# First gathers of a graph attention kernel taken from x instead of the score table

**Profile.** One profiled execution on the slowest core, in us unless ns is written; L12 is line 12 of the kernel. 1 busy time (PEld: TensorE's weight loads), 2 busy tenths in 40 slices (PEclk: granted clock), 3 DMA queues, 4 the chain that ended last, 5 costly groups with the idle time before them and its releaser, 6 DMA issues.

```text
span 4275.9 us, 61506 instructions
## 1 busy us (share of the span) xinstructions
PE 3039.4 (71%) x15384; PEld 2714.2 (63%) x15385; DVE 2447.9 (57%) x5289; ACT 592.7 (14%) x1493; POOL 3160.3 (74%) x3300
## 2 busy tenths in 40 slices
PE   4666666666666666666678878778778778878784
PEld 3666666666666566566667767667666667766663
DVE  6555555555555555555675555555555555555555
ACT  0000000000000000000121111111111111111111
POOL 7777777777777777777457777777777777777775
PEclk6555555555555555555576666766666666676765
DMA  5222222222222222222033333333333233333221
GB/s 141 41 42 41 41 41 40 41 41 40 42 40 41 41 41 41 40 41 41 15 70 67 65 67 67 64 67 67 64 67 67 64 67 67 64 67 67 64 62 23
DMA packets 402729, 232.19 MB, mean 54 GB/s; under 512 B 291875, under 2 KB 349956, under 8 KB 402053
## 3 DMA queue, kind: packets, MB, share of 16 engines
q0 software_dynamic: 103168, 107.50, 15.1%
q1 hardware_dynamic: 296694, 119.26, 10.9%
q10 hardware_dynamic: 2446, 1.76, 0.2%
HBM read 222.94 MB, written 5.30 MB: 53 GB/s over the span
## 4 chain that ended last, share of the span: by engine, by line
POOL 72%; issue 23%; DVE 2%; PE 1%; DMA 0%; ACT 0%; DVEq 0%; SPq 0%; POOLq 0%
POOL zring L472 72%; PE ps L774 0%; DVE arena L1269 0%; PE ps L715 0%; DVE small L1152 0%; DVE hh L899 0%; DMA big<-in_x_dram 0%; PE ps L879 0%; DVE small L1151 0%; POOL arena L486 0%; DVE arena L1132 0%; POOL arena L517 0%; DVEq L327 0%; DVE arena L1198 0%; DVE arena L1163 0%
## 5 line engine op out<-in xcount | busy, mean ns | idle before, releaser
L472 POOL DMA_INDIRECT zring<-xtab,srcT x1612 | 1539.7, 955 | 500.8 <-issue 491.2
L472 POOL DMA_INDIRECT zring<-htab,srcT x1612 | 1528.1, 948 | 512.0 <-issue 491.3
L715 PE MATMUL ps<-arena,big 128*128 128x32 f32 x3232 | 622.8, 362 | 234.7 <-DVE accB L1023 135.6
L715 PEld LDWEIGHTS ps<-arena,big 128*128 128x128 f32 x3232 | 600.7, 286 | 273.5 <-issue 273.5
L715 PE MATMUL ps<-arena,zring 128*65 128x32 f32 x3232 | 395.5, 297 | 340.1 <-issue 237.1
L735 PE MATMUL ps<-ident,arena 128*128 128x2 f32 x1616 | 377.2, 355 | 355.5 <-DVE arena L995 355.5
L715 PEld LDWEIGHTS ps<-arena,zring 128*65 128x65 f32 x3232 | 370.9, 229 | 397.0 <-issue 397.0
L735 PEld LDWEIGHTS ps<-ident,arena 128*128 128x128 f32 x1616 | 359.9, 328 | 382.5 <-DVE arena L995 335.5
L993 DVE TENSOR_TENSOR_SCAN ps<-neg,arena,ps 128x512 f32<-128x512 bf16 x402 | 518.0, 1289 | 52.5 <-issue 16.7
L995 DVE TENSOR_TENSOR_SCAN arena<-neg,ps 128x512 f32<-128x512 bf16 x404 | 493.1, 1220 | 13.8
L699 PEld LDWEIGHTS ps<-drop,pick 128*128 128x128 f32 x1616 | 374.0, 301 | 173.6 <-issue 173.6
(11 more groups left out here) (170 smaller groups left out, 2593.8 us busy)
## 6 DMA issues: line engine op xcount, KB each, us to landing
neg<-negd SPq DMA_DIRECT2D x808, 64.0 KB, 2.6
big<-in_edge_attr_dram SPq DMA_DIRECT2D x202, 128.0 KB, 2.7
zring<-xtab,srcT POOLq DMA_INDIRECT x1612, 2.5
zring<-htab,srcT POOLq DMA_INDIRECT x1612, 2.5
arena<-in_edge_attr_dram SPq DMA_DIRECT2D x200, 128.0 KB
big<-sdd SPq DMA_DIRECT2D x1, 3136.0 KB, 11.4
htab<-hh SPq DMA_DIRECT2D x7, 224.0 KB, 2.4
big<-in_x_dram SPq DMA_DIRECT2D x1, 1372.0 KB
```

Of the source, the lines that this page charges most:

```text
L472: g.indirect_dma_start(zz[k % NZ][:, s, 0:w], None, tab[:, :], bass.IndirectOffsetOnAxis(ap=srcT[:, k * SPC + s:k * SPC + s + 1], axis=0)) ...
L715: last = pe.matmul(bank(5 + s % 2, 0, NW)[0:rows_, :], lhs[b][:, s, 0:rows_], oh[s2][:, s, 0:NW], start=s < 2, stop=s >= SPC - 2)
```

**Old kernel.**

- time, median of 3 runs: 4271.43 us (4269.62 to 4271.99)
- profiled execution: its own time, and its span: 4277.75 us, 4275.9 us
- busy: TensorE, VectorE, ScalarE, GpSimd: 3039.4, 2447.9, 592.7, 3160.3 us
- chain that ended last: GpSimd 72%, issue 23%, VectorE 2%, TensorE 1%
- gathers from `xtab`: 1,612, mean, sum: 955 ns, 1539.7 us
- gathers from `htab` (second layer): 1,612, mean, sum: 948 ns, 1528.1 us

**Task.**

```python
h_trans = features @ W_att_w.T + W_att_b
s_src, s_dst = h_trans @ a1, h_trans @ a2
e = leaky_relu((s_src[src] + s_dst[dst] + bias) * scaling, 0.2)      # scaling = 1/8, bias 5 for type 0
exp_e = exp(e - segment_max(e, dst)[dst])
alpha = exp_e / (segment_sum(exp_e, dst)[dst] + 1e-09)
h_neigh = segment_sum((features @ W1.T + b1)[src] * alpha[:, None], dst)
h1 = leaky_relu(features + h_neigh + (features * h_neigh) @ W2.T + b2, 0.2)
x1 = layernorm(x + h1)
# second layer: eh = edge_attr @ Wfcr.T; h = x1 @ Wfc.T; softmax of eh per destination and feature,
# agg = segment_sum(alpha * (h[src] + eh), dst); out = layernorm(x1 + relu(agg + h @ loop_W))
```

**Patch.** The source rows are loaded ahead of x on the sync queue, and the four attention weights move to ScalarE's queue. VectorE converts the source rows first, so that the source table is made before the scores. The first eight chunks of the first layer are gathered from x itself (64 columns); the ones beside them in the ring are written once, and VectorE works out the source score of those chunks from the gathered rows (a product, a reduction and two small operations per chunk). The chunks after them come from `xtab` as before. VectorE takes GpSimd's product for the destination scores, and its scratch for the source product moves from the ring to `acc[0]`. ScalarE clears both arrays of totals, the second after the score table is built.

```diff
@@ -179,6 +180,8 @@
         pe_ = sb("pe_", [P, 2 * SPC])
         junk = carve(SPC * NW)
         eb = carve(CH)
+        zv = carve(SPC * D).rearrange("p (s c) -> p s c", c=D)
+        ss_row = carve(SPC)
 
         at[0] = 0
 
...
@@ -224,7 +227,7 @@
         rows_src = hh[:, :, :].rearrange("p a b -> p (a b)")[:, NT * XW:NT * XW + BLK * P].bitcast(i32).rearrange(
             "p (b j) -> p b j", j=P)
         XG = 25
-        xv = zring[:, 0:XG * D].rearrange("p (t c) -> p t c", c=D)
+        xv = acc[0][:, 0:XG * D].rearrange("p (t c) -> p t c", c=D)
         xvd = big[:, NT * D:2 * NT * D].rearrange("p (t c) -> p t c", c=D)
         vsd = sb("vsd", [P, 2, D + 1])
         v_const = sb("v_const", [P, 2])
...
@@ -346,9 +347,8 @@
                 sp.dma_start(rows_[rest:rest + 1, nb, 0:E % P],
                              arr[(whole + rest) * P:E].rearrange("(q j) -> q j", q=1)).then_inc(done, 16)
 
-            for view, w in ((wAtt[:, 0:D], Watt), (wa[:, 0:1], a[0:D, :]), (wa[:, 1:2], a[D:2 * D, :]),
-                            (wAtt[:, D:D + 1], batt.rearrange("(o i) -> o i", i=1))):
-                sp.dma_start(view, w).then_inc(s_watt, 16)
+            sp.wait_ge(s_const, 1)
+            tiles_of(rows_src, src, s_rsrc)
 
             sp.wait_ge(s_xpad, 1)
             full = N // NT
...
@@ -357,7 +357,6 @@
             sp.dma_start(xp[full:full + 1, 0:N - full * NT, :],
                          x[full * NT:N, :].rearrange("(p t) c -> p t c", p=1)).then_inc(s_xp, 16)
             sp.wait_ge(s_const, 2)
-            tiles_of(rows_src, src, s_rsrc)
             tiles_of(rows_dst, dst, s_rdst)
 
             sp.wait_ge(s_xones, 1)
...
@@ -453,19 +452,14 @@
             g.affine_select(out=ident[:, :], in_=ident[:, :], compare_op=ALU.not_equal, fill=1.0,
                             base=0, pattern=[[-1, P]], channel_multiplier=1).then_inc(s_const, 1)
             g.iota(iota_i[:, :], pattern=[[1, P]], base=0, channel_multiplier=0).then_inc(s_const, 1)
-            for t, value in ((ones[:, :], 1.0), (tiny[:, :], 1e-30), (WRd[:, :], 0.0), (bndM[:, :], -BIG), (neg[0][:, CH:CH + 1], 0.0),
+            for t, value in ((ones[:, :], 1.0), (zring.rearrange("p (s c) -> p s c", c=XW)[:, :, D:D + 1], 1.0), (zero[:, :], 0.0), (tiny[:, :], 1e-30), (WRd[:, :], 0.0), (bndM[:, :], -BIG), (neg[0][:, CH:CH + 1], 0.0),
                              (neg[1][:, CH:CH + 1], 0.0), (neg[2][:, CH:CH + 1], 0.0), (neg[3][:, CH:CH + 1], 0.0), (W1b[:, :], 0.0), (xs[:, NT - 1, :], 0.0),
                              (W2d[:, :], 0.0), (WHd[:, :], 0.0), (WLd[:, :], 0.0)):
                 g.memset(t, value).then_inc(s_const, 1)
             g.memset(xtb[:, :, D:D + 1], 1.0).then_inc(s_xones, 1)
-            g.memset(acc[1][:, :], 0.0).then_inc(s_clear, 1)
-            g.wait_ge(s_xp, 48)
-            g.wait_ge(s_vs, 1)
-            g.tensor_tensor(xvd, xp, vsd[:, 1:2, 0:D].to_broadcast([P, NT, D]), ALU.mult).then_inc(s_xd, 1)
-            g.memset(acc[0][:, :], 0.0).then_inc(s_clear, 1)
-
-            def gather(L, tab, zz, w, freed):
-                for k in range(NCH):
+
+            def gather(L, first, last, tab, zz, w, freed):
+                for k in range(first, last):
                     if k >= NZ:
                         g.wait_ge(freed, k - NZ + 1)
                     for s in whole_slots(k // UNROLL, k):
...
@@ -474,8 +468,9 @@
                                              ).then_inc(L[f"z_loaded_{k % NZ}"], 16)
 
             g.wait_ge(s_srcT, 1)
+            gather(layers[0], 0, NZ, x, z0, D, layers[0]["sum_done"])
             g.wait_ge(s_xtd, 32)
-            gather(layers[0], xtab, z0, XW, layers[0]["sum_done"])
+            gather(layers[0], NZ, NCH, xtab, z0, XW, layers[0]["sum_done"])
 
             def merge(L, t, rows_):
 
...
@@ -529,6 +524,9 @@
         @block.scalar
         def _(act):
 
+            for view, w in ((wAtt[:, 0:D], Watt), (wa[:, 0:1], a[0:D, :]), (wa[:, 1:2], a[D:2 * D, :]),
+                            (wAtt[:, D:D + 1], batt.rearrange("(o i) -> o i", i=1))):
+                act.dma_start(view, w).then_inc(s_watt, 16)
             for view, w in ((wW1, W1), (wW2[:, 0:D], W2), (wW2[:, D:P], W2), (wWfc[:, 0:D], Wfc), (wWfc[:, D:P], Wfc),
                             (wWfcr[:, 0:D], Wfcr), (wWfcr[:, D:P], Wfcr), (loopS[:, :], loopW),
                             (b2b[:, :], b2.rearrange("(i o) -> i o", i=1).to_broadcast([P, D]))):
...
@@ -544,6 +542,10 @@
             full = (NT - 1) * P
             act.dma_start(xs[:, 0:NT - 1, :], x[0:full, :].rearrange("(t p) c -> p t c", p=P)).then_inc(s_x, 16)
             act.dma_start(xs[0:N - full, NT - 1, :], x[full:N, :]).then_inc(s_x, 16)
+
+            act.activation(acc[1][:, :], zero[:, :].to_broadcast([P, ACCW]), ACT.Copy).then_inc(s_clear, 1)
+            act.wait_ge(s_xtb, 2)
+            act.activation(acc[0][:, :], zero[:, :].to_broadcast([P, ACCW]), ACT.Copy).then_inc(s_clear, 1)
 
             def exp_fac(L, m, u, lag):
                 k, s4, n4, _, _ = lagged(m, u, lag)
...
@@ -886,18 +888,14 @@
             dve.memset(xp[96:P, N % NT:NT, :], 0.0).then_inc(s_xpad, 1)
             dve.memset(sdst[:, NPAD:ACCW], 0.0)
 
+            dve.wait_ge(s_rsrc, 48)
+            chain(dve.tensor_copy(rowf, rows_src))
+            dve.sem_inc(s_rowf, 1)
+            dve.memset(rows_src[:, BLK - 1, :], 1).then_inc(s_pads, 1)
+
             dve.wait_ge(s_vsp, 1)
             chain(dve.tensor_copy(vsd[:, :, :], bank(7, 0, 2 * D + 2).rearrange("p (v c) -> p v c", v=2)))
             chain(dve.tensor_scalar(v_const[:, :], vsd[:, :, D], 0.125, None, ALU.mult))
-            dve.sem_inc(s_vs, 1)
-
-            dve.wait_ge(s_xp, 48)
-            for t in range(0, NT, XG):
-                n = min(XG, NT - t)
-                chain(dve.tensor_tensor(xv[:, 0:n, :], xp[:, t:t + n, :], vsd[:, 0:1, 0:D].to_broadcast([P, n, D]), ALU.mult))
-                chain(dve.tensor_reduce(node_sum[:, 0, t:t + n], xv[:, 0:n, :], AX.X, ALU.add))
-                dve.tensor_scalar(xtb[:, t:t + n, D + 1], node_sum[:, 0, t:t + n], 0.125, v_const[:, 0:1],
-                                  ALU.mult, ALU.add).then_inc(s_xtb, 1)
             dve.wait_ge(s_const, NCONST)
             dve.tensor_copy(iota[:, :], iota_i[:, :])
             for h in range(2):
...
@@ -910,20 +908,23 @@
                 return [t.rearrange("p (t h) -> p h t", h=2)[:, h, :] for h in range(2)]
 
 
-            dve.wait_ge(s_rsrc, 48)
-            chain(dve.tensor_copy(rowf, rows_src))
-            dve.sem_inc(s_rowf, 1)
-            dve.memset(rows_src[:, BLK - 1, :], 1).then_inc(s_pads, 1)
-
-            dve.wait_ge(s_xd, 1)
-            chain(dve.tensor_reduce(node_sum[:, 1, :], xvd, AX.X, ALU.add))
-            dve.tensor_scalar(sd_nodes[:, :], node_sum[:, 1, :], 0.125, v_const[:, 1:2], ALU.mult, ALU.add).then_inc(s_sdn, 1)
-
             dve.wait_ge(s_rowT, 1)
             for h in range(2):
                 last = dve.tensor_copy(halves(srcT)[h], ps[:, h * HT:(h + 1) * HT])
             chain(last)
             dve.sem_inc(s_srcT, 1)
+
+            dve.wait_ge(s_xp, 48)
+            chain(dve.tensor_tensor(xvd, xp, bank(7, D + 1, 2 * D + 1).unsqueeze(1).to_broadcast([P, NT, D]), ALU.mult))
+            chain(dve.tensor_reduce(node_sum[:, 1, :], xvd, AX.X, ALU.add))
+            chain(dve.tensor_scalar(sd_nodes[:, :], node_sum[:, 1, :], 0.125, v_const[:, 1:2], ALU.mult, ALU.add))
+            for t in range(0, NT, XG):
+                n = min(XG, NT - t)
+                chain(dve.tensor_tensor(xv[:, 0:n, :], xp[:, t:t + n, :], bank(7, 0, D).unsqueeze(1).to_broadcast([P, n, D]), ALU.mult))
+                chain(dve.tensor_reduce(node_sum[:, 0, t:t + n], xv[:, 0:n, :], AX.X, ALU.add))
+                dve.tensor_scalar(xtb[:, t:t + n, D + 1], node_sum[:, 0, t:t + n], 0.125, v_const[:, 0:1],
+                                  ALU.mult, ALU.add).then_inc(s_xtb, 1)
+            dve.sem_inc(s_sdn, 1)
 
             dve.wait_ge(s_wT, 1)
             dve.tensor_copy(W1b[0:D, 0:D], bank(6, 0, D)[0:D, :])
...
@@ -1047,7 +1048,13 @@
                 if live(m, k):
                     dve.wait_ge(L[f"z_loaded_{z8}"], n8 * (16 * SPC) + 16 * len(whole_slots(m, k)))
                     dve.wait_ge(s_sdst_edge, (k + 1) * SPC)
-                    dve.tensor_tensor(ts[:, sl], us[:, sl], z0[z8][:, :, D + 1], ALU.add).then_inc(s_score_part, 1)
+                    if isinstance(k, int) and k < NZ:
+                        chain(dve.tensor_tensor(zv, z0[z8][:, :, 0:D], vsd[:, 0:1, 0:D].to_broadcast([P, SPC, D]), ALU.mult))
+                        chain(dve.tensor_reduce(ss_row, zv, AX.X, ALU.add))
+                        chain(dve.tensor_scalar(ss_row, ss_row, 0.125, v_const[:, 0:1], ALU.mult, ALU.add))
+                        dve.tensor_tensor(ts[:, sl], us[:, sl], ss_row, ALU.add).then_inc(s_score_part, 1)
+                    else:
```

(8 more changed lines are left out.)

**After the run.** Change in run time: -0.51%.

The changed kernel takes 4249.4 us (median of 6 runs, 4248.27 to 4252.06), the kernel before 4271.52 us beside it (6 runs, 4269.62 to 4273.01). The ratio is 0.9949, with a 95% interval of 0.994 to 0.9959: 22.1 us faster, with 17.5 to 25.6 us inside the interval.

The account below looks back on a forecast made before the run. The prediction took GpSimd's 1,612 row gathers per layer to pace the kernel, the first gather setting the end. From 4271.52 us, 21 to 22 us of earlier start less 1 us of slower gathers gave 4251 us, range 4245 to 4258.

Parts of the forecast that it names:

- the prediction's first step: GpSimd's gathers, layer 0: the first gather's moment sets the end, which moves as much unless the ring of eight chunks fills.
- the time of the first gather: Start of layer 0 on GpSimd: first gather near 14 us, perhaps 13, instead of 35.55; 21 to 22 us gained.
- The sum: Source rows to first gather: flag about 1 us, issues about 4, landing 2, cast to gather 7.1; near 14 us.
- 21 to 22 us of start: First gather on GpSimd: gain claimed from starting without the score table, 21 to 22 us.
- 1 us of slower gathers: Gathers running beside the loads: 1 us added to the time because the loads slow them.
- The ring: Eight-chunk ring, layer 0: first sums near 86 us, ninth chunk's gathers at 94 us, so no stall, though not by much.
- written terms, 56, 27 and 8 us: VectorE, layer 0: tables about 56 us, 27 us to the first chunk's addition, 8 us new work; first sums near 86.
- feared 29 us of slow gathers beside the loads: Early gathers while loads fill queues: 20 at 2.39 us instead of 0.95 lose 29 us, about 4279 us; slower chance 0.02.

Follow-up runs that it names:

- second comparison: The changed kernel, unedited, timed and traced again beside the kernel before: 4250.18 us against 4270.79, ratio 0.9951.

**Why the prediction was right, and where it was off.**

**The main cause.** Most of the 22.1 us (20.6 in a second comparison) comes from the first of GpSimd's gathers, which starts 16.2 to 17.9 us earlier (35.55 and 36.38 us in two traces of the kernel before, 19.34 and 18.47 in two of the changed one). From there on GpSimd issues its 1,612 gathers of the first layer without a pause, one in about 1.25 us, so that all that follows is moved by as much. It is shown by the wait put back alone: with the changed kernel's first gather held until the score table was stored, at 39.49 us, the time was that of the kernel before (ratio 0.9999, 0.9989 to 1.0009). That the moment of the first gather sets the end was the prediction's first step, and it holds: over five traces of altered kernels the first gather moved by 25.9 us and the span by 25.8.

**How the gain divides.** The clears and the product taken off GpSimd, alone, brought the first gather to 30.05 us and 7.0 us of time: VectorE's small operation took 0.25 us instead of 9.12 and its product 1.75 instead of 5.46, where in the kernel before both had ended only when GpSimd was done. The rest of the earlier start, some 11 us, comes from the source table made first together with the dropped wait for the score table. The two need each other: with the new order and the wait kept, the score table was late and the first gather came at 39.49 us, later than in the kernel before. The Trainium skill ("SBUF — State Buffer", section "Who interferes with whom") says that VectorE and GpSimd share a pair of SBUF ports as an exclusive lock, so that the later one blocks until the other is done. The trace agrees: VectorE's small operation of 9.12 us ended at 26.03, beside the end of GpSimd's second clear at 25.98. The product behind it ended at 26.03 too; whether it waited for GpSimd or only for the operation ahead of it isn't shown. The lines of the kernel before:

```profile
16.91 9.12 DVE L899 TENSOR_SCALAR hh<-node_sum,v_const 128x25 f32<-128x25 f32 x1
20.56 5.42 POOL L465 MEMSET accA<- 128x6400 f32 x1
20.57 5.46 DVE L897 TENSOR_TENSOR zring<-big,vsd 128x1536 f32<-128x1536 f32 x1
```

**The step that was off: the time of the first gather.** The prediction put it near 14 us, perhaps 13, and hence 21 to 22 us of gain; it came at 19.34 and 18.47. The sum (a flag at 1 us, 4 us of issues, 2 us to land, then 7.1 us from cast to gather) put the cast at about 7 us, and it ran at 7.29; but that is two errors that cancel, since the issues took 1.8 us (0.98 to 2.80) and the cast waited 4.5 us more for the rows. What the sum left out is TensorE's program order. The transposes of the source rows stand behind the products with the attention weights, and the change moved these weights to ScalarE's queue. There the last of them took 10.24 us to land; in the kernel before it took 2.3 us, on the sync queue and issued ahead of the large loads. TensorE waited for it until 13.08. With the transposes put ahead of these products the first gather came at 13.64 us, the predicted place, and the kernel took 25.5 us less than the kernel before. The waits of TensorE in the changed kernel, from its start to 40 us, name it:

```profile
PE ps L668 <- DVEq L941: 19.4, 1, 19.4
PE ps L673 <- DMA wl<-in_L_gnn_W_att_b_dram: 13.1, 1, 13.1
```

The load itself in the changed kernel, and then in the kernel before (queue, KB, us from issue to landing):

```profile
wl<-in_L_gnn_W_att_b_dram ACTq DMA_DIRECT2D x1, 0.2 KB, 10.2
...
wl<-in_L_gnn_W_att_b_dram SPq DMA_DIRECT2D x1, 0.2 KB, 2.3
```

The Trainium skill ("Trainium Kernel Development and Optimization", section "Key Constraints") says that DMAs from the different queues run on the same 16 DMA engines and interleave, so that a second queue saves only issue time. The trace agrees in that a queue of its own gave this load no faster way: 0.2 KB issued at 2.71 us landed at 12.95, while 768 KB of source rows, 768 KB of destination rows and over 1,500 KB of x were under way from the other. The first weight on the same queue, 16 KB issued at 0.77 us before any of these, landed in 2.6 us, so it isn't the queue by itself.

**Why the time was right all the same.** The mechanism was right: the kernel was forecast at 4251 us and took 4249.4. That it came within 2 us is partly luck. The predicted gain of 20.5 us was made of 21 to 22 us of start less 1 us of slower gathers. Measured were 16.2 to 17.9 us of start, 3 to 6 us less, and 2.3 to 3.0 us from the stage between the layers, which wasn't foreseen. That makes 18.5 to 20.9 us. What is left of the 22.1 and the 20.6 us lies within the intervals (17.5 to 25.6 us for the first) and within what executions differ by in the pace of the gathers: 3 ns in the median gather between two executions of the unchanged kernel.

**The stage between the layers.** Both engines start their first merge of the totals at the same moment. Before, GpSimd was first and took 2.06 us, VectorE 3.01 us; with GpSimd relieved, VectorE is first with 1.09 us and GpSimd takes 3.02. The later engine's time is about the sum of both (3.01 of 2.06 and 1.09, 3.02 of 1.09 and 2.06), as if it waited for the whole of the other, and TensorE's next products hang on VectorE's result. VectorE's 1.9 us less would be the larger part of the 2.3 to 3.0 us; the rest isn't explained, and no run tested this pair alone. The pair in the second trace of the kernel before, and then in the changed kernel:

```profile
2089.33 2.06 POOL L486 TENSOR_TENSOR arena<-accA,accB 65x896 f32<-65x896 f32 x1 [29.55 <-DVEq L1130]
2089.33 3.01 DVE L1132 TENSOR_TENSOR arena<-accA,accB 65x896 f32<-65x896 f32 x1
```

```profile
2073.62 3.02 POOL L481 TENSOR_TENSOR arena<-accA,accB 65x896 f32<-65x896 f32 x1 [29.48 <-DVEq L1137]
2073.62 1.09 DVE L1139 TENSOR_TENSOR arena<-accA,accB 65x896 f32<-65x896 f32 x1
```

The order was the same in both traces of the kernel before, and the other way in all five traces of kernels with GpSimd relieved. Why the order turned is open.

**The other points.** The ring didn't fill: the prediction expected the first sums near 86 us and the ninth chunk's gathers at 94, and the trace has the sums ended at 88.8 and the gather at 101.86. (Its written terms, 56, 27 and 8 us, add up to 91 and belong to the first addition to the totals, which came at 95.16; TensorE's sums end some 5 us ahead of that, at 82.39 by 87.53 in the kernel before.) The tables came at 63.56 us instead of 56, held by the loads of the type rows and the store of the flags, which the prediction didn't count; the margin of 13 us took that. The feared 29 us of slow gathers beside the loads didn't come: of the first 64 gathers three came more than 1.65 us after the one ahead, where the plain step is 1.25 us, in both traces of the changed kernel as in both of the kernel before. The longest steps were 1.99 and 2.69 us in the changed kernel, 2.69 in the kernel before.

**What to carry to other kernels.**

When one engine issues without a pause to the end of a stage, and no buffer behind it fills, it is the moment of its first instruction that counts, and a wait on the way to it costs about its full length. After loads are reordered, follow the short chain to that instruction through every engine's program order: a product that isn't needed for it, standing ahead on TensorE and waiting for a 0.2 KB load, cost about 5 us here. Compare the stretches between marks in two traces of the unchanged kernel before a difference of a few us is given to a change.

**What the runs showed of the hardware that was not expected.**

- A granted clock of 1.00 (2.4 GHz) instead of 0.50 (1.2 GHz) over the whole first layer gave no shorter time. Of the changed kernel's first six executions those at a mean clock of 0.58 took 4248.27 to 4249.0 us and those at 0.82 to 0.83 took 4249.79 to 4252.06; of the five in the second comparison, 4249.89 to 4251.31 and 4248.83 to 4250.76. In the traced execution with 1.00 the clock stood there from the first slice on.
- Where VectorE and GpSimd start a merge of the same totals in the same hundredth of a microsecond, one of them takes 1 to 2 us more than the other way round (1.09 or 3.01 us for VectorE, 2.06 or 3.02 for GpSimd), and which one it was stayed the same in every trace of a kernel.
- A load of 0.2 KB took 9.4 to 10.6 us on ScalarE's queue beside large loads, in four traces, and 2.3 us on the sync queue ahead of them, in three.
